# Layer 1's attention tail by row tile, and one score table in place of two

**Profiler page.** One profiled execution on the slowest core, in us unless ns is written; L12 is line 12 of the kernel. 1 busy time (PEld: TensorE's weight loads), 2 busy tenths in 40 slices (PEclk: granted clock), 3 DMA queues, 4 the chain that ended last, 5 costly groups with the idle time before them and its releaser, 6 DMA issues.

```text
span 502.9 us, 7503 instructions
## 1 busy us (share of the span) xinstructions
PE 434.8 (86%) x2604; PEld 408.0 (81%) x2604; DVE 358.8 (71%) x773; ACT 257.0 (51%) x568; POOL 211.9 (42%) x180
## 2 busy tenths in 40 slices
PE   3899999999999999999999999978899999200384
PEld 3899888999999999899999888867899999200383
DVE  3797668786444468988888884677677777648757
ACT  4654444454333334666667664224566665307842
POOL 6110115566542353777788861000066777700000
PEclk9999999999999999999999999999899999755598
DMA  8799963333333397332223327970000000072003
GB/s 272 285 266 175 411 258 125 111 122 132 121 127 130 129 295 194 85 42 29 31 32 41 43 42 191 385 313 1 0 3 1 2 2 2 1 280 96 1 1 125
DMA packets 26895, 61.63 MB, mean 123 GB/s; under 512 B 13168, under 2 KB 14576, under 8 KB 26352
## 3 DMA queue, kind: packets, MB, share of 16 engines
q1 hardware_dynamic: 14416, 54.78, 31.1%
q0 software_dynamic: 12448, 6.46, 9.2%
HBM read 51.81 MB, written 9.40 MB: 122 GB/s over the span
## 4 chain that ended last, share of the span: by engine, by line
PE 67%; DVE 10%; POOL 8%; issue 5%; ACT 4%; DMA 4%; SPq 1%; DVEq 0%; POOLq 0%; ACTq 0%
PE psum L1058 19%; PE psum L1060 19%; PE psum L1059 19%; POOL tab_score L487 8%; PE psum L1173 3%; PE psum L1094 2%; DMA w_raw<-in_w_stream 2%; PE psum L1270 2%; PE psum L1271 2%; ACT p L661 1%; PE psum L1300 1%; DMA sc<-tab_score 1%; DVE m L994 1%; DVE stats L896 1%; DVE xn L895 1%
## 5 line engine op out<-in xcount | busy, mean ns | idle before, releaser
L471 POOL DMA_INDIRECT tab_count<-same,idx x51 | 86.0, 1686 | 34.0 <-DMA tab_count<-same,idx 22.1
L453 POOL DMA_INDIRECT tab_mask<-wedge,idx x51 | 54.3, 1065 | 95.1 <-DMA tab_mask<-wedge,idx 50.9
L487 POOL DMA_INDIRECT tab_score<-score_e,idx x51 | 53.6, 1051 | 80.6 <-DVE score_e L967 60.9
L714 DVE TENSOR_TENSOR w_lo<-w_raw,w_hi 128x1024 fp32r<-128x1024 f32 x55 | 67.7, 1233 | 22.1 <-ACT w_hi L499 21.6
L1058 PE MATMUL psum<-xT_hi,w_hi 128*128 128x384 f32 x192 | 66.7, 348 | 9.7 <-DVE w_lo L755 6.6
L1270 PE MATMUL psum<-lr_hi,onehot 128*128 128x260 f32 x306 | 73.6, 284 | 0.0
L1271 PE MATMUL psum<-lr_lo,onehot 128*128 128x260 f32 x306 | 73.5, 283 | 0.0
L1059 PE MATMUL psum<-xT_lo,w_hi 128*128 128x384 f32 x192 | 65.5, 341 | 0.0
L1060 PE MATMUL psum<-xT_hi,w_lo 128*128 128x384 f32 x192 | 65.5, 341 | 0.0
L499 ACT ACTIVATE w_hi<-w_raw 128x1024 fp32r<-128x1024 f32 x55 | 57.7, 1052 | 11.3 <-DMA w_raw<-in_w_stream 9.3
L1270 PEld LDWEIGHTS psum<-lr_hi,onehot 128*128 128x128 f32 x306 | 58.1, 190 | 0.0
(11 more groups left out here) (199 smaller groups left out, 1068.7 us busy)
## 6 DMA issues: line engine op xcount, KB each, us to landing
w_raw<-in_w_stream SPq DMA_DIRECT2D x60, 512.0 KB, 3.6
tab_score<-far SPq DMA_DIRECT2D x2, 2304.0 KB, 16.6
src_row<-in_srcL SPq DMA_DIRECT2D x1, 3264.0 KB, 13.6
dst_row<-in_dstL SPq DMA_DIRECT2D x1, 3264.0 KB, 20.8
sc<-tab_score SPq DMA_DIRECT2D x4, 768.0 KB, 9.8
xT_raw<-in_xT SPq DMA_DIRECT2D x4, 384.0 KB, 5.3
xn<-in_x SPq DMA_DIRECT2D x1, 1536.0 KB, 17.7
xn<-in_bo POOLq DMA_DIRECT2D x3, 512.0 KB, 14.7
```

The lines of the kernel that those rows point to most:

```text
L453: eng.indirect_dma_start(tab_mask[i], bass.IndirectOffsetOnAxis(ap=idx0[:, t:t + 1].bitcast(U32), axis=0), wedge[:, t:t + 1], None).then_i ...
L471: eng.indirect_dma_start(tab_count[t % 2], bass.IndirectOffsetOnAxis(ap=idx1[:, t:t + 1].bitcast(U32), axis=0), same[:, t:t + 1], None, co ...
L487: eng.indirect_dma_start(tab_score[t % 2], bass.IndirectOffsetOnAxis(ap=idx1[:, t:t + 1].bitcast(U32), axis=0), score_e[:, NT + t, :], Non ...
L714: eng.tensor_tensor(w_slot(w_lo, wo_lo, down_lo, g), w_raw[:, g % RAW, :], w_slot(w_hi, wo_hi, down_hi, g).bitcast(F32), ALU.subtract).the ...
```

**Timings so far.**

| | before |
|---|---|
| median of 3 runs | 504.94 us |
| profiled execution, its own time | 504.84 us |
| its span | 502.9 us |
| busy in the span: PE, DVE, ACT, POOL | 434.8, 358.8, 257.0, 211.9 us |
| chain that ended last, by engine | PE 67%, DVE 10%, POOL 8%, issue 5%, ACT 4%, DMA 4% |
| last score scatter lands | 442.1 us |

**Task.**

```python
# x: (384, 1024); HID 256, H 4 heads, D 64; edges (src, dst), pairs can occur more than once
x = x * rsqrt(mean(x * x) + 1e-6) * rms_w
x = x @ W_down
xl = (x @ Wl).reshape(n, H, D);  xr = (x @ Wr).reshape(n, H, D)
msg = xl[src] + xr[dst]
act = where(msg > 0, msg, 0.2 * msg)
e = einsum('ehd,hd->eh', act, att)
m = segment_max(e, dst)
p = exp(e - m[dst])
alpha = p / (segment_sum(p, dst)[dst] + 1e-16)
out = segment_sum(alpha[..., None] * xl[src], dst).reshape(n, HID)
return layernorm(residual + out @ W_up)   # (384, 1024)
```

**Patch.** There is one score table with three scatters in flight. For each edge, VectorE compares its key with the keys of the 256 edges in front of its tile (`window`, during layer 0, from rows that DMA broadcasts out of a small key table); edges with a hit go to dump rows, three sets of 128. The counts enter as `Ln` inside the exponent, so that one VectorE instruction makes the negated score and its minimum, and one ScalarE instruction the exponential and its sum. The division is moved behind the product with the features. Transposes, products (now with the probabilities as the stationary operand and 64 columns moving), up projection, residual and norm go row tile by row tile. The new tables and buffers, their semaphores and the order of the stores are otherwise as the diff shows; `link` makes VectorE wait for its own instruction.

```diff
-PIECES = [(0, slice(0, N * H1 // 2)), (0, slice(N * H1 // 2, N * H1)), (1, slice(0, N * H1)), (2, slice(0, N * H1))]
+FLIGHT = 3
+WINDOW = (FLIGHT - 1) * P
...
-        tab_score = [nc.dram_tensor(f"tab_score{i}", [NN + P, H1], F32, kind="Internal").ap() for i in range(2)]
+        tab_score = nc.dram_tensor("tab_score", [NN + FLIGHT * P, H1], F32, kind="Internal").ap()
+        tab_key = nc.dram_tensor("tab_key", [WINDOW + E], F32, kind="Internal").ap()
...
-        sc1 = at("sc1", 42 * K, [P, NT, N * H1], F32)
         p1 = at("p1", 60 * K, [P, NT, H1, N], F32)
-        at_hi = at("at_hi", 78 * K, [P, H1, NT, N], F32R)
-        at_lo = at("at_lo", 42 * K, [P, H1, NT, N], F32R)
+        at_hi = at("at_hi", 78 * K, [P, 2, NT, H1 * P], F32R)
+        at_lo = at("at_lo", 90 * K, [P, 2, NT, H1 * P], F32R)
...
+                if g == K0 + 1:
+                    eng.wait_ge(key_lin_ready, 2)
+                    eng.dma_start(tab_key[WINDOW:WINDOW + E].rearrange("(p c) -> p c", c=ET), key_lin[:]).then_inc(key_stored, 16)
+                    eng.dma_start(tab_key[0:WINDOW].rearrange("(p c) -> p c", p=P), no_key[:]).then_inc(key_stored, 16)
...
+                if 0 <= (j := g - K0 - 9) < EG:
+                    if j == 0:
+                        eng.wait_ge(key_stored, 32)
+                        eng.wait_ge(same_ready, EG)
+                        eng.wait_ge(idx_ready, EG)
+                    if j >= 2:
+                        eng.wait_ge(window_done, j - 1)
+                    eng.dma_start(key_rows[:, j % 2, :], tab_key[GT * P * j:GT * P * (j + 1) + WINDOW].partition_broadcast(P)) \
+                       .then_inc(key_rows_loaded[j % 2], 16)
...
-            for i in range(2):
-                eng.wait_ge(score_put[i], 16 * ((ET + 1 - i) // 2))
+            for i in range(FLIGHT):
+                eng.wait_ge(score_put[i], 16 * (ET // FLIGHT))
             eng.wait_ge(msg_done, GT * (EG + 1))
-            for r, half in PIECES:
-                for sc, tab in zip((sc0, sc1), tab_score):
-                    rows_r = tab[r * P * N:(r + 1) * P * N, :].rearrange("(p s) h -> p (s h)", p=P)
-                    eng.dma_start(sc[:, r, half], rows_r[:, half]).then_inc(scores_loaded[PIECES.index((r, half))], 16)
+            for r in range(NT):
+                eng.dma_start(sc0[:, r, :], tab_score[r * P * N:(r + 1) * P * N, :].rearrange("(p s) h -> p (s h)", p=P)) \
+                   .then_inc(scores_loaded[r], 16)
...
-                if t >= 2:
-                    eng.wait_ge(score_put[t % 2], 16 * (t // 2))
-                eng.indirect_dma_start(tab_score[t % 2], bass.IndirectOffsetOnAxis(ap=idx1[:, t:t + 1].bitcast(U32), axis=0),
-                                       score_e[:, NT + t, :], None).then_inc(score_put[t % 2], 16)
+                if t >= FLIGHT:
+                    eng.wait_ge(score_put[t % FLIGHT], 16 * (t // FLIGHT))
+                eng.indirect_dma_start(tab_score, bass.IndirectOffsetOnAxis(ap=idx2[:, t:t + 1].bitcast(U32), axis=0),
+                                       score_e[:, NT + t, :], None).then_inc(score_put[t % FLIGHT], 16)
...
+            eng.wait_ge(count_floor, 1)
+            eng.activation(count[:], count[:], ACT.Ln).then_inc(log_count_ready, 1)
+
             def exponential1(r):
 
-                eng.wait_ge(max1_ready, r + 1)
                 for h in range(H1):
...
+                    eng.wait_ge(max1_ready, H1 * r + h + 1)
+                    eng.activation(p1[:, r, h, :], p1[:, r, h, :], ACT.Exp, scale=-1.0, bias=neg_max1[:, r, h:h + 1],
+                                   accum_out=sum1[:, r, h:h + 1]).then_inc(exp1_done, 1)
+
+            def prob1_hi(r):
+
+                if r >= 2:
+                    eng.wait_ge(av1_done, r - 1)
+                for i in range(NT):
+                    eng.wait_ge(t1_done, NT * r + i + 1)
+                    eng.activation(at_hi[:, r % 2, i, :], bank[i], ACT.Copy).then_inc(at_hi_ready, 1)
+
+            def out1_hi(r):
+
+                eng.wait_ge(o2_turned, r + 1)
+                eng.activation(o2_hi[:, r % 2, :, :], bank[3 + 3 * (r % 2)][:, HID:2 * HID].rearrange("p (f n) -> p f n", f=2),
+                               ACT.Copy).then_inc(o2_hi_ready, 1)
+
+            def deviation(r):
+
+                eng.wait_ge(var_ready, NT + r + 1)
+                eng.activation(st1[:, r, 2:3], st1[:, r, 0:1], ACT.Sqrt).then_inc(std_ready, 1)
+
             def norm2(r):
 
                 eng.wait_ge(norm_ready, r + 1)
                 eng.activation(xn[:, r, :], xn[:, r, :], ACT.Identity, scale=st1[:, r, 4:5], bias=st1[:, r, 5:6]) \
                    .then_inc(x2_ready, 1)
 
-            for r in range(NT):
-                eng.wait_ge(var_ready, NT + r + 1)
-                eng.activation(st1[:, r, 2:3], st1[:, r, 0:1], ACT.Sqrt).then_inc(std_ready, 1)
-                if r < NT - 1:
-                    norm2(r)
+            exponential1(0)
+            prob1_hi(0)
+            exponential1(1)
+            exponential1(2)
+            prob1_hi(1)
+            out1_hi(0)
+            prob1_hi(2)
+            deviation(0)
+            out1_hi(1)
+            norm2(0)
+            out1_hi(2)
+            deviation(1)
+            norm2(1)
+            deviation(2)
...
+            def window(j):
+
+                if not 0 <= j < EG:
+                    return
+                eng.wait_ge(key_rows_loaded[j % 2], 16 * (j // 2 + 1))
+                if j:
+                    eng.wait_ge(window_done, j)
+                for i in range(GT):
+                    t = GT * j + i
+                    ins = eng.tensor_scalar(key_hits[:, i, :], key_rows[:, j % 2, i * P:i * P + WINDOW], key0[:, t:t + 1], 0.0,
+                                            ALU.is_equal, ALU.add, accum_out=earlier[:, t:t + 1])
+                ins.then_inc(window_done, 1)
+
+            def score_index():
+
+                eng.wait_ge(window_done, EG)
+                for i in range(FLIGHT):
+                    eng.tensor_scalar(gap2[:, i:ET:FLIGHT], key1[:, i:ET:FLIGHT], dump_row[:, 0:1], float(P * i),
+                                      ALU.subtract, ALU.subtract)
+                link(eng.scalar_tensor_tensor(out=fresh[:], in0=earlier[:], scalar=0.0, in1=keep[:], op0=ALU.is_equal,
+                                              op1=ALU.mult))
+                link(eng.tensor_tensor(gap2[:], gap2[:], fresh[:], ALU.mult))
+                for i in range(FLIGHT):
+                    ins = eng.tensor_scalar(idx2[:, i:ET:FLIGHT], gap2[:, i:ET:FLIGHT], dump_row[:, 0:1], float(P * i),
+                                            ALU.add, ALU.add)
+                ins.then_inc(idx2_ready, 1)
...
+                if g == K0 + 5 + EG:
+                    score_index()
...
+            eng.wait_ge(count_ready, 16)
+            eng.tensor_scalar(count[:], count[:], 1.0, None, ALU.max).then_inc(count_floor, 1)
...
             def maxima1(r):
 
...
+                eng.wait_ge(scores_loaded[r], 16)
+                if r == 0:
+                    eng.wait_ge(log_count_ready, 1)
+                for h in range(H1):
+                    eng.tensor_tensor_reduce(p1[:, r, h, :], sc0[:, r, :].rearrange("p (s h) -> p h s", h=H1)[:, h, :],
+                                             count[:, r, :], -1.0, -FAR, ALU.add, ALU.min,
+                                             neg_max1[:, r, h:h + 1]).then_inc(max1_ready, 1)
+
+            def prob1_lo(r):
+
+                for i in range(NT):
+                    eng.wait_ge(at_hi_ready, NT * r + i + 1)
+                    eng.tensor_tensor(at_lo[:, r % 2, i, :], bank[i], at_hi[:, r % 2, i, :].bitcast(F32),
+                                      ALU.subtract).then_inc(at_lo_ready, 1)
+
+            def weighted1(r):
+
+                eng.wait_ge(exp1_done, H1 * (r + 1))
+                link(eng.tensor_scalar(sum1[:, r, :], sum1[:, r, :], EPS_DEN, None, ALU.add))
+                link(eng.reciprocal(inv_sum1[:, r, :], sum1[:, r, :]))
+                eng.wait_ge(av1_done, r + 1)
+                eng.tensor_tensor(o2[:, r % 2, :].rearrange("p (h d) -> p h d", h=H1),
+                                  bank[3 + 3 * (r % 2)][:, 0:HID].rearrange("p (h d) -> p h d", h=H1),
+                                  inv_sum1[:, r, :].unsqueeze(2).to_broadcast([P, H1, D1]), ALU.mult).then_inc(o2_ready, 1)
+
+            def out1_lo(r):
+
+                eng.wait_ge(o2_hi_ready, r + 1)
+                eng.tensor_tensor(o2_lo[:, r % 2, :, :], bank[3 + 3 * (r % 2)][:, HID:2 * HID].rearrange("p (f n) -> p f n", f=2),
+                                  o2_hi[:, r % 2, :, :].bitcast(F32), ALU.subtract).then_inc(o2_lo_ready, 1)
+
+            def residual1(r):
+
+                residual(r, up_done, 4 + 2 * (r % 2))
...
+            maxima1(0)
+            maxima1(1)
+            prob1_lo(0)
+            maxima1(2)
+            weighted1(0)
+            prob1_lo(1)
+            out1_lo(0)
+            prob1_lo(2)
+            residual1(0)
```

(164 more changed lines are left out.)

32 lines of the change are left out of this document (6 added, 26 removed).

**Predicted.** TensorE, then GpSimd's score scatters, were taken to bound the kernel up to the last landing, leaving the 60.8 us tail to improve. 504.9 less 8.4 saved, plus 3 (1 layer 0, 2 clock or narrow products), gave 499.5 us, 8 in 10 between 493 and 507.

**Effect.** Slower: a run takes 2.5% more time than it did.

The changed kernel takes 517.96 us (median of 4 runs, 514.70 to 519.18) against 504.53 us for the kernel before (4 runs, the three of the table before and one of 504.13): ratio 1.0254, 95% interval 1.0201 to 1.0308. The profiled execution took 517.13 us with a span of 515.3 us.

The account below looks back on a forecast made before the run.

Parts of the forecast that it names:

- let the last score scatter land at 442.1 us as before: End of the GpSimd score scatters: the change doesn't shorten them, since GpSimd's own issue sets their pace; landing at 442.1 us.
- The step that failed in the sum: Layer 0: VectorE's 17 window searches and index computation, mostly in slack, may hold TensorE up about 1 us near the mask merge.
- The 1.2 us that I put for a group of three: Layer 0, VectorE: each of the 17 window searches takes about 1.2 us.
- 52.4 us behind the last scatter (8.4 saved): Tail: last statistics end at 490.2 us instead of 498.6, with 4.3 us left after them, saving 8.4 us.
- the narrow products of the first tile at 0.2 us and all later ones at full clock: Tail, TensorE: 108 products of 64 columns, 0.2 us each for tile 0, then 0.1 at full clock, 3.6 us a tile.
- 2 us more for narrow products or a late clock: Tail: an allowance of 2 us added to the sum against slow narrow products or a clock that rises late.
- the start of tile 0's up projection: Tail: first products end at 462 us; up projection of tile 0 runs from 466.9 to 469.7 us.
- The strongest way to slower: Tail: gaps between tiles keep TensorE at 0.50, products and transposes cost double, ending some 11 us later, 516 us; slower overall 0.16.
- a third scatter in flight brings nothing: Score scatters: GpSimd's own issue sets their pace, so a third one in flight doesn't shorten them.
- the scores of tile 0 arrive earlier: Start of the tail: 3 loads in place of 8 and no maximum of two tables; tile 0 put at 448.2 us.
- strided scores cost a little less than was put: Tail, VectorE: one fused instruction per head over strided scores takes about 0.87 us, making 3.5 us a tile.

**Why the prediction was wrong.**

**The main cause, which the prediction did not have: layer 0's mask comes late, and the new key loads have a large part in it.** The prediction let the last score scatter land at 442.1 us as before; it landed 13.1 us later, which is the loss (12.4 us between the two traces' spans, 13.4 between the medians). To find equal pairs in the tiles in front, the change broadcasts 17 blocks of 320 KB to all partitions while GpSimd scatters the layer 0 mask in chains of dependent small DMAs. From 108 to 146 us the DMA engines' share is 0.73 instead of 0.36, and the last mask scatter is issued at 184.6 us instead of 169.8. VectorE then waits 11.0 us for the tables and TensorE 9.5 us, plus 2.2 us at half clock on restart.

That nearly all of the loss passes through the late mask is shown: with a third of the mask scatters left out of both kernels, so that the mask couldn't be late, they took 507.99 and 505.95 us. That layer 0's new work makes it is shown too: all of it added to the kernel before gave 516.28 us, and the loads with the small key table alone gave 516.67, against 506.91. How it divides is shown less well. With the key table and two of the loads the kernel before took 514.36 us against 508.50, so the times alone don't give the other fifteen a share. The traces give them one: the last 30 mask scatters took 71.4 to 79.7 us in the five traces with all loads, and 65.3 to 69.6 in the four with two or none. That the loads delay each landing by crowding the DMA engines is my reading of this and was not shown: the median time from issue to landing of a mask scatter was 3.7 us after, 3.4 and 3.6 with the same loads in the old kernel, and 3.3 and 3.9 in the two traces of the kernel before.

Part of the 13.4 us is the kernel before: run again, it had medians of 506.9 to 510.0 us, and a trace in which its own mask was 4.1 us late. The changed kernel with idle TensorE products added took 515.06 us, 8.2 us more than the kernel before beside it.

**The step that failed in the sum** was "mostly in slack, but near the mask merge they may hold TensorE up for about 1 us", said of VectorE's searches. The 1.2 us that I put for a group of three was about right: one takes 1.29 us. I priced the engine and put the loads that feed it at nothing, without a reason. The searches really are in slack, as far as the runs resolve it: with them and only two loads the kernel before lost 5.9 us, without them also 5.9. That it loses 5.9 us to little more than a small key table and two loads was a surprise; which part does it stays open. What I should have read in the profile before: GpSimd waited 50.9 us for its own mask scatters, and VectorE's merge started at 184.6 us on tables that had landed about 183 us. A wait that shows as zero had under 2 us of slack, at the end of three chains of 17 dependent DMAs.

**The tail: the order of work was right, its clock was not.** I forecast 52.4 us behind the last scatter (8.4 saved), with the narrow products of the first tile at 0.2 us and all later ones at full clock, and 2 us more for narrow products or a late clock. It took 60.1, so that term should have been 7.7. Up to the start of tile 0's up projection, 24.6 us behind the landing, the forecast held (24.8). Then that projection took 5.3 us instead of 2.8, the third tile's products ended 41.4 us behind the landing instead of 36, and the last statistics 55.8 instead of 48.1. The products themselves were sized well: 0.111 us at full clock and 0.213 at half, against my 0.1 and 0.2. The failed assumption is that the clock rises with the first tile's work and stays up while TensorE works. It stayed at 0.50 through 10.8 us of gapless narrow products and transposes, rose at about 485.5 us, behind the up projection, and fell at about 492.3 us, in the middle of an unbroken row of 64-column products. Keeping TensorE busy before the tail alone gave 59.0 us; there the clock fell within the first transposes already. Keeping it busy, with 16 filler products ahead of the first tile's products and 256 columns moving in each product, gave a clock of 1.00 until the last product and a tail of 50.0 us. The share of the width alone isn't separated from that of the fillers; that the clock cost the tail its gain is shown, since the products only became longer.

**The strongest way to slower** that I named, 516 us by a clock that stays at 0.50, came close to the measured time for the wrong reason. It had the tail end 11 us later than before; behind the last scatter the tail was 0.7 us shorter than before. The clock ate 7.7 us of the 8.4 that were to be saved, and the 13.1 us came from layer 0.

**What held:** a third scatter in flight brings nothing (73.6 us from the first issue to the last, 73.7 before; in the trace of before GpSimd waited 0.3 us in all for score scatters to land); the scores of tile 0 arrive earlier (4.6 us behind the landing, 6.1 forecast; before, the first half of them after 7.6); strided scores cost a little less than was put (0.76 us a head, 0.87 forecast; the rows that it was said to rest on, 2.87 us for four heads and 0.08 for the accumulator, make 0.80).

**What stays open:** why the last 30 mask scatters took 77.7 to 79.7 us with the changed kernel's layer 0 and 71.4 and 74.8 with the same loads in the kernel before, and which small addition delays the first 21 by 3 to 5 us there. In the kernels with fewer mask scatters the changed one's trace was 4.2 us behind at the last score scatter (2.0 us by medians). There the mask and residual loads come earlier, at the time of the loads of key rows, and one of these took 12.0 us. In the changed kernel itself the mask wait and the restart at half clock account for 11.7 of the 12.2 us at the start of attention; the last 0.9 us up to the last score scatter were not traced.

**What to carry to other kernels.**

Before adding DMA traffic to a stretch where "the DMA engines are a third busy", look for chains of dependent small DMAs in it, and ask who waits at their end and with how much slack; a wait of zero can be 2 us away. Price the loads that feed new work on an idle engine, not only the work. When an operand is turned so that few columns move, check the granted clock in the new stretch: here four times the columns cost 8% a product at full clock (0.120 us against 0.111), and with filler products in the gap ahead of them the clock stayed. Trace the kernel before more than once: its own last mask scatter moved by 4.9 us between two traces.

**What the runs showed of the hardware that wasn't expected.**

- TensorE's granted clock fell from 1.00 to 0.50 while the engine was busy without a gap: from 486.6 to 492.3 us it ran only products with 64 moving columns, 0.111 us apart (after transposes from 485.1). In the kernel with idle products ahead of the tail it fell again, at 490.3 us, 5.5 us into such a row. With 256 columns, 0.120 us apart, and filler products ahead, it stayed at 1.00. It also failed to rise: from 466.8 to 477.6 us TensorE ran 64-column products and then transposes without a gap at 0.50; in the kernel with idle products the same work stayed at 0.50 for 10.6 us and then rose. The rise at 485.5 us came behind twelve gapless 512-column products (from 479.9 to 485.1 us, at 0.50). So having no gap was not enough, either to raise the clock or to keep it; what it follows instead was not shown.
- A product of 64 columns (fp32r, a new stationary block each) cost nearly as much as one of 256: 0.111 and 0.120 us at full clock.
- The stall at the mask merge cost more than its length: 9.5 us of idle TensorE were followed by about 4.9 us at half clock, worth 2.2 us.
- The kernel before itself ranges from 503.2 to 513.4 us between executions; one with a last mask scatter at 174.7 us instead of 169.8 took 508.73 instead of 504.84.
